# Head pairs side by side on TensorE, in fp16, in an attention and feed-forward kernel on eight cores

## The chip, the cores and the metric

One Trainium2 chip; all 8 cores run the same program, each on its own sequence of the batch. The metric is the device time in microseconds of the slowest core. TensorE is called PE, VectorE DVE, ScalarE ACT, GpSimd POOL, and SyncE, which issues the DMAs, SP.

## The reference

Per core x is [1024, 256] in fp32. A transformer block and a gated feed-forward follow, each with a residual sum and a layer norm:

```python
q, k, v = heads(xn @ Wq + bq), heads(xn @ Wk + bk), heads(xn @ Wv + bv)   # 16 heads of 16
q, k = apply_rope(q), apply_rope(k)
scores = einsum('bhid,bhjd->bhij', q, k) / sqrt(16)
probs = softmax(scores * mask + (1 - mask) * -1e9)                        # causal
x = layernorm(x + x + einsum('bhij,bhjd->bhid', probs, v) @ Wo + bo)
xr, xk = mu_r * x + (1 - mu_r) * x_prev, mu_k * x + (1 - mu_k) * x_prev
x = layernorm(x + x + sigmoid(xr @ W_r) * (square(relu(xk @ W_k)) @ W_v))
```

## The kernel before

**Beginning.** x is normalised, turned by PE (`turn`), and multiplied by Wk and Wq in two halves of 512 tokens (`project`). DVE multiplies by the rotary tables (`products`, L663) and combines (`rotate`, L669 and L670). Each of q and k is cut into three bf16 parts (`high`, `middle`, `low`), written to DRAM and read back by SP as a stack: 6 products of parts times 16 dimensions are 96 rows, one slice of it for each of the 16 heads (`q_st`, `k_st`). `load_stacks` reads one half of the tokens for one group of four heads.

**Two passes.** The work is cut into 12 stages: 4 groups of heads for tokens 0 to 511, 512 to 767 and 768 to 1023. The first pass (steps `max`, PE at L1047) makes the scores by query into one of three PSUM banks, and DVE takes the row's maximum from it: off the diagonal with `tensor_reduce` (L734), on it with a custom instruction that adds the causal mask and takes the maximum (L731). The maxima of a stage are merged (L746), cut into three bf16 parts on DVE (`split`, L758 to L763), turned by PE (`mturn`), copied by DVE (`mrow`), written to DRAM and read back into three more rows of the q stack (`mwrite`, `mload`). The second pass (`weights`, PE at L1075) makes scores minus maximum by key, with 99 rows, ACT takes the exponential (L914), POOL zeroes the part above the diagonal (`cut`), and PE sums values (`pv`, L1097: four heads at once, in 32 columns of the array each). `osum`, `oturn`, `onorm` bring a stage's sum back to rows by token and divide.

**Feed-forward.** Five steps of 2, 2, 2, 1 and 1 tiles of 128 tokens run `aturn` to `out`. Each has four dense fp32 products (L986, L1144) in the bank DENSE, and two layer norms: moments on DVE, `rdev` on POOL, the scaling on DVE.

**Order.** `attention_order` plays the whole program through with costs and due times when the kernel is built, and gives one list, `STEPS`. Each engine walks it and does its own kind of step, so each engine's order is fixed and it waits in place. Semaphores tell when a bank is filled and when it is read.

## Time and profile before

| | us |
|---|---|
| median of 3 runs (lowest to highest) | 240.06 (239.29 to 240.37) |
| the profiled execution's span, slowest core | 238.1 |
| spans of the eight cores | 230.1 to 238.1 |
| PE busy | 204.2 (86%) |
| DVE busy | 173.7 (73%) |
| ACT busy | 111.3 (47%) |
| POOL busy | 70.1 (29%) |
| moved by DMA | 16.58 MB |

The profiled execution is known by its span alone, 238.1 us from the first to the last instruction; the runs' median lies 2.0 us above it. Busy time counts the time in which an engine has an instruction in work; for PE the ends are modelled, so a busy PE isn't one that streams all the time. A timeline row gives start, length, engine and line; "x8" means that eight instructions are merged in it.

### The profile page before, as it was taken

The numbers are of one execution on the slowest core, as the hardware profiler recorded it, in microseconds if no ns is written. First come the engines' busy times: TensorE is split into PE (matmuls) and PEld (weight loads), VectorE is DVE, ScalarE is ACT, GpSimd is POOL, SyncE is SP. The second block draws the span as 40 slices with busy tenths as digits, with TensorE's granted clock in tenths as the row PEclk, the third lists the DMA queues.
The fourth block names the chain that finished last, engine by engine and source line by source line (L and its number), as shares of the span: only waits on it lengthen the run. The fifth ranks groups of instructions, "written<-read, shape, count | busy, mean of one in ns | idle before, by whom it ended". The sixth has DMA issues, their size and how long they took to land.

```text
span 238.1 us, 4422 instructions; the slowest of 8 cores (230.1 to 238.1 us)
## 1 busy us (share of the span) xinstructions
PE 204.2 (86%) x1454; PEld 113.4 (48%) x1454; DVE 173.7 (73%) x548; ACT 111.3 (47%) x218; POOL 70.1 (29%) x100
## 2 busy tenths in 40 slices
PE   7499881997798499799999999999999999979680
PEld 7454431662223155344454456445545666457660
DVE  0675998489968379998998888997887704544833
ACT  2030752153153266383675545666566587633120
POOL 2360629638024135623410202420120302302102
PEclk9857996599659689999999999999999999999677
DMA  5991568997299900000000000000000010100011
GB/s 151 291 199 37 188 211 169 194 216 260 90 176 180 180 8 5 3 5 2 1 5 3 3 0 6 0 3 2 0 5 0 5 45 0 48 0 3 0 44 44
DMA packets 17183, 16.58 MB, mean 70 GB/s; under 512 B 1816, under 2 KB 16649, under 8 KB 17161
## 3 DMA queue, kind: packets, MB, share of 16 engines
q1 hardware_dynamic: 17161, 16.30, 29.0%
q8 instruction: 12, 0.20, 0.4%
q14 instruction: 10, 0.08, 0.1%
HBM read 10.33 MB, written 5.87 MB: 68 GB/s over the span
## 4 chain that ended last, share of the span: by engine, by line
PE 54%; DVE 25%; DMA 9%; issue 5%; ACT 2%; SPq 2%; POOL 2%; POOLq 0%; DVEq 0%; ACTq 0%
PE bank L1097 12%; PE bank L1075 11%; PE bank L1047 10%; PE bank L986 10%; DVE junk L731 5%; DMA max_rows<-mturn 5%; DVE mx L734 4%; PE bank L1144 4%; PE bank L978 2%; DMA x_sb<-in_x 2%; DVE stats L639 2%; DVE mulc L663 1%; DVE rot_k L670 1%; DVE muls L663 1%; DMA q_stack<-max_rows 1%
## 5 line engine op out<-in xcount | busy, mean ns | idle before, releaser
L914 ACT ACTIVATE probs<-bank 128x512 f32<-128x512 f32 (+1 forms) x148 | 76.3, 592 | 43.6 <-PE bank L1075 43.0
L731 DVE CUSTOM_DVE_ANT_0 junk<-bank,causal 128x128 bf16<-128x128 f32 (+3 forms) x128 | 56.3, 485 | 14.6 <-PE bank L1047 14.2
L1047 PE MATMUL bank<-k_stack,q_stack 96*128 96x512 bf16 (+3 forms) x192 | 55.6, 353 | 2.8 <-DVE mx L731 1.6
L1075 PE MATMUL bank<-q_stack,k_stack 99*128 99x256 bf16 (+3 forms) x288 | 50.3, 284 | 4.3 <-DMA q_stack<-max_rows 3.2
L608 POOL TENSOR_SCALAR_AFFINE_SELECT probs<-probs 128x512 f32<-128x512 f32 x32 | 20.4, 645 | 90.4 <-ACT probs L914 90.4
L1097 PE MATMUL bank<-probs,v_padded 128*32 128x256 f32 (+2 forms) x640 | 45.7, 373 | 1.4 <-POOL probs L608 1.1
L734 DVE TENSOR_REDUCE mx<-bank 128x1 f32<-128x512 f32 x64 | 41.5, 683 | 5.6 <-PE bank L1047 5.6
L1075 PEld LDWEIGHTS bank<-q_stack,k_stack 99*128 99x128 bf16 x288 | 24.0, 99 | 26.4 <-issue 10.4
L1047 PEld LDWEIGHTS bank<-k_stack,q_stack 96*128 96x128 bf16 x192 | 17.9, 103 | 28.8 <-issue 14.7
L1097 PEld LDWEIGHTS bank<-probs,v_padded 128*32 128x32 f32 x640 | 14.3, 109 | 19.7 <-issue 16.7
L986 PE MATMUL bank<-w_v,xnT 128*128 128x256 f32 x32 | 10.7, 465 | 6.8 <-ACT v_padded L876 5.2
L531 POOL TENSOR_SCALAR vare<-mv 128x2 f32<-128x2 f32 (+2 forms) x12 | 2.3, 192 | 42.9 <-DVE mv L644 42.7
L923 ACT ACTIVATE osum<-bank 128x256 f32<-128x256 f32 (+1 forms) x12 | 5.5, 455 | 18.9 <-PE bank L1097 18.9
L834 DVE SCALAR_TENSOR_TENSOR z<-r_sb,bank 128x512 f32<-128x512 f32 (+1 forms) x5 | 2.9, 579 | 13.2 <-PE bank L986 13.2
L986 PEld LDWEIGHTS bank<-w_v,xnT 128*128 128x128 f32 x32 | 6.6, 229 | 10.6 <-issue 7.5
L1144 PE MATMUL bank<-xk,w_kk 128*128 128x256 f32 (+1 forms) x40 | 9.7, 406 | 2.1 <-DVE xk L823 2.1
L978 PE MATMUL bank<-xnT,w_k 128*128 128x512 f32 x16 | 9.6, 758 | 1.1 <-ACT xnT L858 1.1
L731 DVE DVE_READ_ACCUMULATOR2_ANT mx<- 128x1 f32 x128 | 10.5, 82 | 0.0
L1144 PEld LDWEIGHTS bank<-xk,w_kk 128*128 128x128 f32 x40 | 7.9, 245 | 3.0 <-DVE xk L823 2.5
L986 PE MATMUL bank<-w_r,xr 128*128 128x256 f32 x32 | 8.9, 428 | 0.0
L534 POOL TENSOR_TENSOR rdev<-vare,exponent 128x2 f32<-128x2 f32 (+2 forms) x12 | 8.5, 705 | 1.0
L864 ACT ACTIVATE parts_k<-rot_k 128x512 bf16<-128x512 f32 x4 | 2.5, 630 | 12.8 <-DVE rot_k L669 10.6
(93 smaller groups left out, 247.9 us busy)
## 6 DMA issues: line engine op xcount, KB each, us to landing
k_stack<-k_parts SPq DMA_DIRECT2D x8, 384.0 KB, 7.5
k_parts<-parts_k SPq DMA_DIRECT2D x4, 384.0 KB, 7.1
q_parts<-parts_q SPq DMA_DIRECT2D x6, 256.0 KB, 2.3
q_stack<-q_parts SPq DMA_DIRECT2D x8, 192.0 KB, 7.7
x_sb<-in_x SPq DMA_DIRECT2D x2, 512.0 KB, 6.6
k_parts<-parts_k SPq DMA_DIRECT2D x4, 256.0 KB, 4.8
q_stack<-q_parts SPq DMA_DIRECT2D x8, 128.0 KB, 8.1
out<-zo SPq DMA_DIRECT2D x3, 256.0 KB, 2.2
```

The costliest lines, as they stand in the source:

```text
L534: pool.tensor_tensor(rdev[:, n, 0:tiles], vare[:, n, 0:tiles], exponent[:, 0:tiles], ALU.pow)\
L608: pool.affine_select(out=tile, in_=tile, compare_op=ALU.is_ge, fill=0.0, base=0, pattern=[[0, HG], [1, P]], channel_multiplier=-1).then_in ...
L731: ins = dve.tensor_tensor_reduce(junk[:, slot, k * w:(k + 1) * w], scores, causal[:, CH - w:], 1.0, LOWEST, ALU.add, ALU.max, dst)
L734: ins = dve.tensor_reduce(dst, scores, AX.X, ALU.max)
L914: act.activation(probs[:, U % RING, heads[0]:heads[-1] + 1, 0:w], banks[S2_BANKS[i % N2]][:, 0:w * len(heads)] .rearrange("p (h t) -> p h ...
L923: act.activation(osum[:, n % 2, 0:w], banks[ACC][:, 0:w], ACT.Identity).then_inc(s_osum, 1)
L978: ins = pe.matmul(bank[:, :], w_sb[n][:, k, c * P:(c + 1) * P], xnT[:, u, k, :], start=(k == 0), stop=(k == KC - 1))
L986: ins = pe.matmul(bank[:, t * D:(t + 1) * D], src[:, k, t * P:(t + 1) * P], w_sb[w][:, k, :], start=(k == 0), stop=(k == KC - 1))
L1047: ins = pe.matmul(banks[S1_BANKS[slot]][:, k * w:(k + 1) * w], q_st[0:STACK, g * HG + h, t * P:(t + 1) * P], k_st[0:STACK, g * HG + h, hal ...
L1075: ins = pe.matmul(banks[S2_BANKS[i % N2]][:, k * w:(k + 1) * w], k_st[0:STACK + SHIFT, g * HG + h, j * P:(j + 1) * P], q_st[0:STACK + SHIF ...
L1097: ins = pe.matmul(banks[ACC][VW * h:VW * (h + 1), o + part * w:o + (part + 1) * w], v_pad[:, j, g * HG + h, :], probs[:, U % RING, h, part ...
L1144: ins = pe.matmul(bank[:, m * width(e):(m + 1) * width(e)], w_sb["kk"][:, k, m * P:(m + 1) * P], turned(xk, e)[:, k, :], start=(k == 0), s ...
```

## The change

What it does, by parts:

- **Parts and stacks.** q and k are cut into two fp16 parts, of which three products are kept: 48 rows. Even heads lie in partitions 0 to 47, odd heads in 64 to 111 of the same pair's slice. Scales for fp16 are worked out from bounds on the weights (`sum_bounds`, `finish_scales`, with squares on ACT, a product with ones on PE and a root on POOL). The tables of the second half are multiplied by the scales on POOL, ahead of `products`.
- **Scores.** A `max` or `weights` item holds heads of one parity. The list pairs items of opposite parity (`PARTNER`), and PE issues their matmuls in turns. The causal mask of the first pass is added by two small matmuls (L1294 of the changed file), so that DVE has one `tensor_reduce` for each item: 160 in all, 112 of them of 512 columns, 32 of 384, 16 of 256.
- **Maxima.** `split` goes from DVE to POOL with two parts, `mrow` from DVE to ACT, and `mload` copies from SBUF to the stack with no DRAM between.
- **Banks.** `max`, `mturn` and all dense steps share four banks; before, `max` had three and dense steps one until the first pass was over.
- **Feed-forward.** In the first three of five steps the two scalings go from DVE to ACT (POOL makes the shift), and `z` from DVE to POOL.
- **Beginning.** The projections of v all stand ahead of the scores. Transposes that nobody reads stand in PE's waits, and after each item of the first pass ahead of the second pass stand two or four matmuls that nobody reads (`keep_awake`).
- **Order.** The planner is new: it knows the two halves of the array, a cost of changing between kinds of matmul, and a list of preferences for each kind.

PE in the middle of the score passes (L1047 and L1286 are the first pass, L1075 and L1309 the second, L1097 and L1376 the sums, L1110 a transpose); before, and then now:

```order
L1075 MATMUL bank3<-q_stack,k_stack 128x512
L1047 MATMUL bank2<-k_stack,q_stack 128x512
L1047 MATMUL bank0<-k_stack,q_stack 128x256 x2
L1075 MATMUL bank4<-q_stack,k_stack 128x384
L1110 MATMUL bank7<-ident,osum 128x128 x4
L1047 MATMUL bank1<-k_stack,q_stack 128x256 x2
L1075 MATMUL bank5<-q_stack,k_stack 128x384
L1047 MATMUL bank2<-k_stack,q_stack 128x512
```

```order
L1376 MATMUL bank6<-probs,v_padded 32x256 x4
L1286 MATMUL bank7<-k_stack,q_stack 128x512
L1309 MATMUL bank4<-q_stack,k_stack 128x256 x2
L1286 MATMUL bank0<-k_stack,q_stack 128x512
L1309 MATMUL bank5<-q_stack,k_stack 128x256 x2
L1376 MATMUL bank6<-probs,v_padded 32x256 x4
L1286 MATMUL bank1<-k_stack,q_stack 128x128
L1309 MATMUL bank3<-q_stack,k_stack 128x256
L1286 MATMUL bank1<-k_stack,q_stack 128x128
```

Before, each score matmul stood alone on 96 or 99 rows of the array. Now first and second pass alternate, on 48 and 50 rows of different halves.

DVE in the beginning, from the middle of the first half's q on; before, and then now:

```order
L663 SCALAR_TENSOR_TENSOR mulc<-bank4,col,cos_sb 128x512
L663 SCALAR_TENSOR_TENSOR muls<-bank4,col,sin_sb 128x512
L669 TENSOR_TENSOR rot_q<-mulc,muls 128x512
L670 TENSOR_TENSOR rot_q<-muls,mulc 128x512
L691 TENSOR_TENSOR rest_q<-rot_q,parts_q 128x512 x2
L696 TENSOR_TENSOR parts_q<-rest_q,parts_q 128x512 x2
L663 SCALAR_TENSOR_TENSOR mulc<-bank0,col,cos_sb 128x512
L663 SCALAR_TENSOR_TENSOR muls<-bank0,col,sin_sb 128x512
L663 SCALAR_TENSOR_TENSOR mulc<-bank1,col,cos_sb 128x512
```

```order
L830 TENSOR_TENSOR rot_q<-mulc,muls 128x512
L831 TENSOR_TENSOR rot_q<-muls,mulc 128x512
L839 SCALAR_TENSOR_TENSOR parts_k<-rot_k,scale,parts_k 128x512 x2
L839 SCALAR_TENSOR_TENSOR parts_q<-rot_q,scale,parts_q 128x512 x2
L824 SCALAR_TENSOR_TENSOR mulc<-bank0,col,late_cos_k 128x512
L824 SCALAR_TENSOR_TENSOR muls<-bank0,col,late_sin_k 128x512
L824 SCALAR_TENSOR_TENSOR mulc<-bank1,col,late_cos_k 128x512
L824 SCALAR_TENSOR_TENSOR muls<-bank1,col,late_sin_k 128x512
L830 TENSOR_TENSOR rot_k<-mulc,muls 128x512
L831 TENSOR_TENSOR rot_k<-muls,mulc 128x512
L824 SCALAR_TENSOR_TENSOR mulc<-bank3,col,late_cos_q 128x512
L824 SCALAR_TENSOR_TENSOR muls<-bank3,col,late_sin_q 128x512
```

The subtraction for a middle part is gone, the low part of k has come to DVE, and the second half's q now follows on DVE as well, where POOL had it.

SP around the maxima of the second stage (`max_rows` is DRAM; a load of a stack's group is four rows here and there); before, and then now:

```order
L461 DMA q_stack<-q_parts 16x4x512
L498 DMA max_rows<-mturn 48x128
L457 DMA k_stack<-k_parts 96x4x512
L461 DMA q_stack<-q_parts 48x4x512
L461 DMA q_stack<-q_parts 32x4x512
L461 DMA q_stack<-q_parts 16x4x512
L503 DMA q_stack<-max_rows 3x4x512
```

```order
L584 DMA k_stack<-k_parts 48x2x512
L584 DMA q_stack<-q_parts 48x2x512
L623 DMA q_stack<-mturn 2x2x512 x2
L584 DMA k_stack<-k_parts 48x2x512
L584 DMA q_stack<-q_parts 48x2x512
L584 DMA k_stack<-k_parts 48x2x512
```

The write to DRAM and the read back, with loads between them, became one pair of copies, and a load of a group moves half the bytes.

The core of the diff:

```diff
-QPART = (0, 1, 2, 0, 1, 0)
-KPART = (0, 0, 0, 1, 1, 2)
...
+QPART = (0, 0, 1)
+KPART = (0, 1, 0)
...
-S1_BANKS, S2_BANKS, ACC, DENSE = (0, 1, 2), (3, 4, 5), 6, 7
...
+S1_BANKS, S2_BANKS, ACC, DENSE = (0, 1, 2, 7), (3, 4, 5), 6, 7
...
+WARM, WARM_LOADED, WARM_TURNED, WARM_STACKS = 20, 28, 7, 5
...
+ORDER = {"S": ("12!", "T", "22!", "1!", "2!", "11!", "D!", "P", "12", "D"),
...
-S1_SLOT = slots(("max", "mturn"), N1)
...
+S1_SLOT = slots(("max", "mturn", *READ_BY), N1)
...
                     elif kind == "mload":
...
-                        sp.wait_ge(s_mwrite[n], 16)
-                        sp.dma_start(q_st[STACK:STACK + SHIFT, g * HG:(g + 1) * HG, t0 * P:t1 * P],
-                                     m_dram[n, 0:SHIFT * HG * (t1 - t0)]
...
+                        sp.wait_ge(s1_read[slot], use + 1)
+                        for odd in range(2):
+                            sp.dma_start(q_st[odd * HALF + STACK:odd * HALF + STACK + SHIFT, g * GP:(g + 1) * GP, t0 * P:t1 * P],
+                                         mturn[odd * SHIFT * GP:(odd + 1) * SHIFT * GP, n % 2, 0:(t1 - t0) * P])\
+                              .then_inc(s_mload[n], 16)
                     elif kind == "out":
                         e = step[1]
...
+                pool.wait_ge(s_table[1], 32)
+                for n in "kq":
+                    sigma = scale[:, 0:1] if n == "q" else scale[:, 1:2]
+                    for table, dst in ((cos_sb, late_cos[n]), (sin_sb, late_sin[n])):
+                        pool.tensor_tensor(dst[:, :], table[:, tokens(1)], sigma.to_broadcast([P, CH]), ALU.mult)\
+                            .then_inc(s_latetable, 1)
...
+                    elif kind == "split":
...
+                        highest = mhigh[:, n % 2, 0:m] if t0 >= CT else mx[:, n % 2, 0, 0:m]
+                        pool.tensor_scalar(mnegative[:, 0:m], highest, -MSCALE, 1.0, ALU.mult, ALU.mult).then_inc(s_negative, 1)
+                        pool.wait_ge(s_negative, n + 1)
+                        part = mparts[:, 0:2 * m].rearrange("p (t o s h) -> p o s h t", o=2, s=SHIFT, h=GP)
+                        whole = mnegative[:, 0:m].rearrange("p (o h t) -> p o h t", o=2, h=GP)
+                        pool.tensor_copy(part[:, :, 0], whole).then_inc(s_mhighpart, 1)
+                        pool.wait_ge(s_mhighpart, n + 1)
+                        pool.tensor_tensor(part[:, :, 1], whole, part[:, :, 0], ALU.subtract).then_inc(s_split, 1)
...
+                                      ALU.bitwise_and).then_inc(s_scalestep, 1)
+                    dve.wait_ge(s_scalestep, 2)
+                    dve.reciprocal(ratio[:, :], scale[:, 0:1]).then_inc(s_scalestep, 1)
+                    dve.wait_ge(s_scalestep, 3)
+                    dve.tensor_scalar(scale[:, 1:2], ratio[:, :], DH ** -0.5, 1.0, ALU.mult, ALU.mult).then_inc(s_scale, 1)
...
-                dve.wait_ge(s_rest["k"], 2)
+                dve.wait_ge(s_low["k"], 2)
                 rotate("k", 1)
...
+                dve.wait_ge(s_latetable, 4)
+                dve.wait_ge(s_rot["k"], 4)
+                products("q", 1, 0)
+                products("q", 1, 1)
+                dve.wait_ge(s_high["q"], 2)
+                dve.wait_ge(s_low["q"], 2)
+                rotate("q", 1)
...
-                            scores = bank[:, k * w:(k + 1) * w]
...
-                                ins = dve.tensor_tensor_reduce(junk[:, slot, k * w:(k + 1) * w], scores, causal[:, CH - w:],
-                                                               1.0, LOWEST, ALU.add, ALU.max, dst)
-                            else:
-                                ins = dve.tensor_reduce(dst, scores, AX.X, ALU.max)
...
+                        dve.tensor_reduce(mx[:, n % 2, half, at:at + tiles * (number - 1) + 1:tiles],
+                                          bank[:, 0:number * w].rearrange("p (h w) -> p h w", h=number), AX.X, ALU.max)\
+                           .then_inc(s1_read[slot], 1)
...
+                def normalise(norm, i, src, dst, tiles, shifts, done):
+                    n = norm + i
+                    act.wait_ge(s_shift, shifts)
+                    for t in range(tiles):
+                        ins = act.activation(dst[:, t, :], src[:, t, :], ACT.Identity, bias=shift[:, n, t:t + 1],
+                                             scale=rdev[:, n, t:t + 1])
+                    ins.then_inc(done, 1)
...
+                    elif kind == "mrow":
...
+                        act.activation(mturn[:, n % 2, 0:w], banks[S1_BANKS[slot]][0:MROWS, 0:w // 2].bitcast(F16),
+                                       ACT.Identity).then_inc(s1_read[slot], 1)
...
-                for _ in range(WARM):
-                    pe.transpose(banks[S2_BANKS[2]][:, 0:P], ident[:, :], ident[:, :])
...
+                unread(WARM)
+                pe.wait_ge(s_x[0], 16)
+                pe.wait_ge(s_x[1], 16)
+                unread(WARM_LOADED)
                 turn(0)
+                unread(WARM_TURNED)
+                pe.wait_ge(s_xnT, KC)
+                pe.wait_ge(s_w["k"], 16)
+                for c in range(2):
+                    project("k", 0, c)
...
+                unread(WARM_STACKS)
...
+                def first_scores(step, k):
+                    n, i = step[1:]
+                    t, half, heads, w, diagonal = ITEMS[n][i]
+                    slot, _ = S1_SLOT[step]
+                    number, base = len(heads), heads[0] % 2 * HALF
+                    if k < number:
+                        pair = STAGES[n][2] * GP + heads[k] // 2
+                        ins = pe.matmul(banks[S1_BANKS[slot]][:, k * w:(k + 1) * w],
+                                        q_st[base:base + STACK, pair, t * P:(t + 1) * P],
+                                        k_st[base:base + STACK, pair, half * CH:half * CH + w],
+                                        start=(k == 0), stop=(not diagonal), skip_group_check=True)
+                    else:
+                        j = k - number
+                        area = banks[S1_BANKS[slot]][:, 0:number * w].rearrange("p (h w) -> p h w", h=number)
+                        ins = pe.matmul(area[:, :, w - P + j * HALF:w], mask[base:base + HALF, 0, j, :],
+                                        mask[base:base + HALF, 1, j, j * HALF:].unsqueeze(1)
+                                        .to_broadcast([HALF, number, P - j * HALF]),
+                                        start=False, stop=(j == 1), skip_group_check=True)
+                    if k == matmuls(step) - 1:
...
+                def second_scores(step, k):
...
+                    ins = pe.matmul(banks[S2_BANKS[slot]][:, k * w:(k + 1) * w],
+                                    k_st[base:base + STACK + SHIFT, pair, j * P:(j + 1) * P],
+                                    q_st[base:base + STACK + SHIFT, pair, t0 * P + o:t1 * P], start=True, stop=True)
+                    if k == len(heads) - 1:
+                        ins.then_inc(s2_filled[slot], 1)
...
+                def keep_awake():
+                    for base, bank in ((0, S2_BANKS[2]), (HALF, ACC)):
+                        ins = pe.matmul(banks[bank][:, :], q_st[base:base + STACK, 0, 0:P], k_st[base:base + STACK, 0, 0:CH],
+                                        start=True, stop=True, skip_group_check=True)
...
+                        also = PARTNER.get(step)
+                        open_scores(step)
+                        for k in range(max(matmuls(step), matmuls(also) if also else 0)):
+                            if k < matmuls(step):
+                                scores(step, k)
+                            if also and k == 0:
+                                begun.add(also)
+                                open_scores(also)
+                            if also and k < matmuls(also):
+                                scores(also, k)
+                        if max(STEPS.index(s) for s in (step, also or step)) < SECOND_PASS and kind == "max":
+                            for _ in range(2 if also else 1):
+                                keep_awake()
```

## Rows read from the trace of the kernel before

**Rows 1.** First line of the page and of its part 1.

```profile
span 238.1 us, 4422 instructions; the slowest of 8 cores (230.1 to 238.1 us)
...
PE 204.2 (86%) x1454; PEld 113.4 (48%) x1454; DVE 173.7 (73%) x548; ACT 111.3 (47%) x218; POOL 70.1 (29%) x100
```

**Rows 2.** Busy time by stretch: start:end, length, then each engine, clock, DMA, GB/s.

```profile
45.10:210.00 164.90, 153.47 (x1276) 78.44 (x1274) 130.76 (x460) 92.57 (x183) 43.63 (x61) 0.94 0.22 48
84.00:103.00 19.00, 17.41 (x167) 8.55 (x166) 17.80 (x55) 10.87 (x24) 9.54 (x12) 0.96 0.02 4
103.00:200.00 97.00, 95.26 (x858) 51.01 (x855) 77.62 (x244) 60.85 (x120) 19.00 (x30) 1.00 0.02 5
60.00:80.00 20.00, 15.08 (x94) 5.36 (x92) 15.12 (x76) 6.19 (x12) 4.81 (x6) 0.71 0.83 152
210.00:238.20 28.20, 17.69 (x74) 14.55 (x74) 14.52 (x43) 5.89 (x14) 3.85 (x10) 0.83 0.06 19
```

**Rows 3.** Timeline of the beginning: start, length, engine, instruction, in brackets the wait.

```profile
12.54 1.57 ACT L858 ACTIVATE xnT<-bank,col 128x512 f32<-128x512 f32 x2 [10.25 <-PE bank L966]
...
16.07 5.92 PE L978 MATMUL bank<-xnT,w_k 128*128 128x512 f32 x8
...
19.98 0.75 DVE L663 SCALAR_TENSOR_TENSOR mulc<-bank,col,cos_sb 128x512 f32<-128x512 f32 x1 [1.79 <-PE bank L978]
...
21.83 3.60 PE L978 MATMUL bank<-xnT,w_q 128*128 128x512 f32 x8
...
23.48 0.69 DVE L669 TENSOR_TENSOR rot_k<-mulc,muls 128x512 f32<-128x512 f32 x1
...
29.75 2.24 DVE L691 TENSOR_TENSOR rest_q<-rot_q,parts_q 128x512 f32<-128x512 f32 x2
...
32.08 1.29 DVE L696 TENSOR_TENSOR parts_q<-rest_q,parts_q 128x512 bf16<-128x512 f32 x2
...
38.16 2.83 DVE L670 TENSOR_TENSOR rot_k<-muls,mulc 128x512 f32<-128x512 f32 x1
...
43.47 0.15 PEld L1047 LDWEIGHTS bank<-k_stack,q_stack 96*128 96x128 bf16 x1
...
45.11 0.29 DVE L731 CUSTOM_DVE_ANT_0 junk<-bank,causal 128x128 bf16<-128x128 f32 x1 [4.13 <-PE bank L1047]
```

**Rows 4.** Timeline of SP and PE, 67 to 82 us: the maxima's way.

```profile
67.75 0.42 SPq L498 DMA_DIRECT2D max_rows<-mturn  x1
...
77.31 0.71 SPq L503 DMA_DIRECT2D q_stack<-max_rows  x1
...
80.67 1.04 PE L1075 MATMUL bank<-q_stack,k_stack 99*128 99x512 bf16 x2 [3.21 <-DMA q_stack<-max_rows]
```

**Rows 5.** Timeline of DVE: three maxima back to back.

```profile
90.47 1.87 DVE L734 TENSOR_REDUCE mx<-bank 128x1 f32<-128x512 f32 x3
```

**Rows 6.** Timeline of PE, 115 to 203 us: scores, weighted sums, dense.

```profile
115.56 0.39 PE L1047 MATMUL bank<-k_stack,q_stack 96*128 96x512 bf16 x1
115.87 0.64 PE L1097 MATMUL bank<-probs,v_padded 128*32 128x256 f32 x8
...
118.24 0.38 PE L1075 MATMUL bank<-q_stack,k_stack 99*128 99x256 bf16 x2
118.46 0.38 PE L1047 MATMUL bank<-k_stack,q_stack 96*128 96x512 bf16 x1
...
201.06 1.89 PE L986 MATMUL bank<-w_o,atT 128*128 128x256 f32 x8
```

**Rows 7.** Timeline of the end, 208 us on.

```profile
208.91 1.07 PE L1097 MATMUL bank<-probs,v_padded 128*32 128x256 f32 x16
...
222.48 3.85 PE L1144 MATMUL bank<-xk,w_kk 128*128 128x128 f32 x16 [1.62 <-DVE xk L823]
```

**Rows 8.** A group of DVE: shapes, count, busy us, mean ns, idle before.

```profile
L823 DVE SCALAR_TENSOR_TENSOR xk<-dx,col,y1T 128x256 f32<-128x256 f32 x6 | 3.0, 542 | 0.0
```

**Rows 9.** Timeline of ACT: four exponentials back to back.

```profile
204.32 2.06 ACT L914 ACTIVATE probs<-bank 128x512 f32<-128x512 f32 x4 [2.19 <-PE bank L1075]
```

979 lines of the change are left out of this document (564 added, 415 removed).

## The prediction

> **What bounds the kernel now.** I read the page's head first: the span is 238.1 us, PE has 204.2 us of work in it and DVE 173.7 [rows 1]. I make the sum against this span; the runs' median of 240.06 lies 2.0 us above it, and I add 2.0 at the end.
>
> Then busy time by stretch [rows 2], with three phases cut at the first maximum, 45.1, and at the end of the last weighted sum, 210.0 [rows 3, 7]. Phase A is the beginning, 45.1 us. Phase B, the two score passes, is 164.9 us. Phase C, the end, is 28.1 us. In B's long middle, 103 to 200, PE is busy 95.3 of 97 us and DVE 77.6: PE is the bound. In 84 to 103 DVE is busy 17.8 of 19.0. Around 60 to 80 neither is full: PE and DVE have 15.1 of 20 each, PEclk is 0.71 and the DMA share 0.83.
>
> The timelines say why. In A, the last low part of q is made at 33.37 (32.08 + 1.29), and PE gets the first stack at 43.47 [rows 3]. Later, the second stage's maxima go to DRAM behind stack loads: written at 67.75, read back at 77.31, and the second pass goes on at 80.67 [rows 4].
>
> **Phase A.** Three changes lie on its path.
> The bias product no longer stands ahead of Wk. xnT is out at 14.11, and `project` starts at about 14.2, not 16.07 [rows 3]. Wk's eight matmuls took 5.92 us and Wq's 3.60, the low clock against the high one for part of the time. DVE's first product began 3.9 us after the start of Wk. With PE kept busy ahead, it should begin 2.0 to 3.9 us after 14.2; I take 2.5, so 16.7 for 19.98: 3.3 us earlier.
> From there to q's low part DVE took 13.4 us. It loses the 2.2 us of L691 and the wait of 0.8 behind ACT ahead of it, and gains two low parts of k at 0.69 or more and five tiny steps for the scales at some 0.25: 13.0, so 29.7.
> The stack needed 10.1 us from there (33.37 to 43.47). A load has half the bytes; with all of it for landings it would stay 10.1, with all of it for bytes 5. I take 7.5, so PE could start at 37.2. But DVE now has all of the second half's products ahead of the first maximum: eight at 0.70 (5.6 us) and four combinations. Such a combination took 0.69 alone and 2.83 while POOL worked on two tensors [rows 3]. I take 1.2, as POOL's tables are done by then; together 10.4. So DVE, not the stack, sets the first maximum: 29.7 + 10.4 = 40. The bounds are 37 (the stack) and 46 (every combination at 2.8).
>
> **Phase B, PE.** A 512-column score matmul takes 0.22 at the high clock (118.24 to 118.46). The 73,728 columns of each pass are 144 such, 31.7 us each. The change adds 128 mask matmuls of 192 columns in the mean, 10.2 us. If two halves run at once, these 73.6 us become 36.8. A sum piece is 0.43 (two take 1.07 against 0.64 for one [rows 6, 7]); 72 piece equivalents make 31. From a 512-column score to a sum is 0.31 instead of 0.22, so changing between the two kinds costs some 0.1 [rows 6]. There were 132 such changes and there are 182 in the new list, 18 us. 40 of these are between half-array scores and dense steps, of which the old trace has none; they cost between nothing and 0.1, and I take 0.1, as the kinds differ in the rows used. The Trainium skill, TensorEngine Tiling, Key Properties, says that a change of tiling mode drains TensorE; by that all 182 cost, and without it the sum would be 4 us of PE work less, about 1 us of time.
> A dense product of two tiles is 1.75 (8 in 1.89, overlapped ends off) [rows 6]; nine lie in B, 16 us; small transposes 7. PE's sum for B is 109 us, against 153.5 busy before.
>
> **Phase B, DVE.** Three maxima in a row take 1.87, so one of 512 columns is 0.60 [rows 5]; 112 of them, 32 at three quarters and 16 at half, with some fixed time, make 88 us. The columns are the same 73,728 as before, so DVE gains little on the maxima themselves. It gains by what leaves: `split`, `mrow`, and two scalings and `z` for six tiles. Ahead of the last maximum the new list also has eight `onorm`, seven merges and the y, moments and xk of two feed-forward steps; with xk's four at 0.54 [rows 8] and the rest at 0.2 to 0.7 these are 11. DVE needs 99 us up to the last maximum.
>
> **Phase B, ACT and POOL.** Four exponentials take 2.06 [rows 9], so 120 full ones, 16 of three quarters and 24 of half make 75; with sums, layer norms, `mrow` and feed-forward 100 us, from the first weights, about 52, on. POOL comes to some 60, its 4 to 5 us of `split` steps hidden behind the next stage's maxima. Neither is the bound: ACT has 123 us of room until B ends at 175. If its steps came later than 75, or its work grew by over 23 us, PE would wait for it in the last stretch.
>
> **Phase B, the sum.** The best stretch before, with DVE nearly the bound, had it 0.94 busy; with three engines tied together I take 0.92: 99 / 0.92 = 107.5 up to the last maximum. After it the list has, up to the last sum, 29 second-pass items (3.2), 16 pieces (6.6), seven dense products (12.1), transposes (1.3) and 35 changes (3.5): 27 us of PE, at the 0.98 of rows 2, 27.6. So B is 135, for 164.9. The gap at 77 to 81 goes, as the copy no longer makes two trips and its queue holds half the bytes; this is inside the 107.5.
>
> **Phase C.** The same dense steps in nearly the same order. 222.48 shows 16 short matmuls in 3.85 with PEclk 0.83 in the phase [rows 2, 7]. The new list has the last three steps' products closer together. I take 26, between 24 and 28.
>
> **Sum.** 40 + 135 + 26 = 201; with 2.0, **203 us**.
>
> **The rivals.**
> *Tighter.* The engines interleave better (0.97 instead of 0.92 gives 5.5 us less), the start comes at 38, the end takes 24: 203 - 5.5 - 2 - 2 = 193. For it: with a fourth bank DVE should wait less for scores, as at its first maximum [rows 3]. Against it: every chain of a maximum now crosses POOL, PE, ACT and SP.
> *The halves don't run at once.* PE's sum in B is then 109 + 36.8 = 146, at 0.98 149, and in the first 12 us of B it has only half its time's worth of work, 6 more: 155, in all 40 + 155 + 26 + 2 = 223. For it: no row before shows two score matmuls at once. Against it: a dense fp32 product of 256 columns takes 0.44 (four of them, shown as eight instructions, in 1.75), and the four matmuls of a sum piece, of 256 columns each in strips of their own, take 0.43 together: strips of the array do run at once. The Trainium skill, TensorE: Matmul & The Clock Gate, Part 3, gives 3.07 for four row strips; two would by that give perhaps 1.5, an estimate, with PE's sum at 120 and the time at some 204.
> *The beginning and the stacks give nothing.* The first maximum stays at 45 because combinations and POOL's tables block each other, and POOL's `split` is held up behind x2 and cuts: 5 + 3 more, 211.
> *The clock drops (slower).* PE is no longer full: 109 of 135 us. In 60 to 80, at 15.1 of 20, the clock was 0.71, and in 84 to 103, at 17.4 of 19, 0.96 [rows 2]. If the clock falls to its lower level of 1.2 GHz over a share s of the 91 us of streaming, PE's sum is 109 + 91 s. B must reach 172 for the whole to be 240; less the 6 us above and the 0.98, that is s = 0.6. At s = 1 the time would be 40 + 210 + 26 + 2 = 278. Against it: in 60 to 80 PE had stood still for 3.2 us in one piece [rows 4], and the new list leaves it no such hole.
> *It doesn't do what it says* (pairs rarely formed): the list pairs 318 of its 320 score items, so this case has no chance of its own.
>
> **Chances.** The forecast, 197 to 210: 0.52. Tighter, 190 to 197: 0.17. The beginning and the stacks give nothing, 208 to 214: 0.10. No overlap or half of it, 212 to 225: 0.10. The clock: 0.04 for s below 0.6, from 215 to 239, and 0.04 for slower. Below 190, by something I don't see: 0.03. The range of 8 in 10 is 191 to 220; it leaves out the edges of the second and fourth case and the clock's. Within 0.5% (1.2 us), about what a measurement of this kernel can tell from no change: 0.01; slower by more 0.04, faster by more 0.95.
>
> **What would show each step.** In the new profile: the first maximum (L909 of the changed file) at 37 to 43. Score matmuls of opposite halves starting within a few hundredths of each other, and 512 columns still 0.22 a pair. DVE 0.9 busy from the first to the last maximum, with the PE clock near 1.00 there. Second-pass items from about 52 on, with no hole of 3 us behind a copy of maxima. A last stretch of about 28 us after the last maximum with PE full. Wrong would be: PE above 0.95 busy while DVE waits for first-pass scores (the halves don't overlap), a clock column of 6 and 7 in the middle, DVE steps with two SBUF inputs stretched to 2 us and more, or ACT as the engine that PE waits for.

## The result and the profile after

The changed kernel takes 0.809 of the time of before (95% interval 0.806 to 0.812): 194.1 us against 240.2, 46 us less. The forecast was 203 us in a range of 191 to 220, so its sign and range held, and its value was 9 us too high; 194.1 lies outside the 197 to 210 to which the forecast gave 0.52. The profiled execution has a span of 192.7 us, 1.7 below its own time. In one of the changed kernel's four executions (216.0 us) the cores of one die ran at clocks of 0.81 to 0.84; the ratios compare executions without such cores, the medians count all.

The head of the page after, against [rows 1], with the granted clock's row from part 2:

```profile
span 192.7 us, 4878 instructions; the slowest of 8 cores (190.7 to 192.7 us)
...
PE 175.5 (91%) x1744; PEld 103.0 (53%) x1744; DVE 145.0 (75%) x315; ACT 119.9 (62%) x256; POOL 76.6 (40%) x157
...
PEclk9999999999999999999999999999999996999997
```

PE has more instructions and 29 us less busy time, DVE 29 us less.

Busy time by stretch, cut at the first maximum, the end of the last maximum, and the end of the last weighted sum (start:end, length, then PE, PEld, DVE, ACT, POOL, clock, DMA share, GB/s):

```profile
0.00:38.20 38.20, 34.25 (x159) 24.03 (x161) 25.84 (x54) 15.52 (x34) 16.76 (x38) 1.00 0.64 170
38.20:139.30 101.10, 98.46 (x1270) 51.48 (x1266) 98.02 (x198) 76.15 (x165) 43.37 (x86) 1.00 0.17 41
139.30:169.30 30.00, 27.98 (x244) 15.45 (x242) 8.33 (x27) 20.57 (x42) 9.18 (x20) 0.94 0.06 19
169.30:192.70 23.40, 14.81 (x78) 12.08 (x78) 12.84 (x39) 7.63 (x18) 7.28 (x14) 0.95 0.07 23
```

Phase A went from 45.1 to 38.2 us, B from 164.9 to 131.1, C from 28.1 to 23.4. In the second row PE and DVE are both 0.97 busy, and the clock is at its upper level, 2.4 GHz. The same row cut in two, where the second pass starts:

```profile
38.20:50.70 12.50, 11.29 (x139) 6.58 (x134) 12.38 (x24) 1.31 (x3) 4.44 (x7) 1.00 0.76 189
50.70:139.30 88.60, 87.17 (x1131) 44.91 (x1132) 85.64 (x175) 74.84 (x162) 38.93 (x79) 1.00 0.09 21
```

In the first 12.5 us DVE is busy 12.4. Which of the two sets the 88.6 us can't be read from it; the experiments say.

Timeline of the beginning, against [rows 3] (start, length, engine, instruction, in brackets the wait):

```profile
12.74 3.70 PE L1151 MATMUL bank<-xnT,w_k 128*128 128x512 f32 x8 [0.40 <-ACT xnT L1004]
...
14.84 0.75 DVE L824 SCALAR_TENSOR_TENSOR mulc<-bank,col,cos_sb 128x512 f32<-128x512 f32 x1 [1.89 <-PE bank L1151]
...
23.53 1.52 DVE L831 TENSOR_TENSOR rot_q<-muls,mulc 128x512 f32<-128x512 f32 x1
24.98 1.79 DVE L839 SCALAR_TENSOR_TENSOR parts_k<-rot_k,scale,parts_k 128x512 f16<-128x512 f32 x2
26.70 1.40 DVE L839 SCALAR_TENSOR_TENSOR parts_q<-rot_q,scale,parts_q 128x512 f16<-128x512 f32 x2
28.02 0.73 DVE L824 SCALAR_TENSOR_TENSOR mulc<-bank,col,late_cos_k 128x512 f32<-128x512 f32 x1
...
35.12 0.69 DVE L830 TENSOR_TENSOR rot_q<-mulc,muls 128x512 f32<-128x512 f32 x1
35.73 0.68 DVE L831 TENSOR_TENSOR rot_q<-muls,mulc 128x512 f32<-128x512 f32 x1
38.15 2.14 DVE L909 TENSOR_REDUCE mx<-bank 128x2 f32<-128x256 f32 x4 [1.74 <-PE bank L1294]
```

DVE is through with its products at 36.4 and waits 1.74 us for scores. A combination beside no work of POOL took 0.69, the one at 23.53, beside a table of POOL, 1.52.

Timeline of PE inside the passes, against [rows 6]:

```profile
100.12 0.64 PE L1376 MATMUL bank<-probs,v_padded 128*32 128x256 f32 x8
100.70 0.39 PE L1286 MATMUL bank<-k_stack,q_stack 48*128 48x512 f16 x1
100.70 0.44 PE L1309 MATMUL bank<-q_stack,k_stack 50*128 50x256 f16 x3
100.93 0.38 PE L1286 MATMUL bank<-k_stack,q_stack 48*128 48x512 f16 x1
```

A first-pass item in one half and a second-pass item in the other start together at 100.70, and the next score of the first half starts 0.23 later. From the sum at 100.12 to the pair are 0.58 us, of which the piece itself is 0.43.

Two groups of part 5's kind: the maxima with their waits, and the unread score pairs of `keep_awake`:

```profile
L909 DVE TENSOR_REDUCE mx<-bank 128x1 f32<-128x512 f32 (+3 forms) x160 | 89.6, 626 | 4.0 <-PE bank L1294 2.2 <-PE bank L1286 1.4
...
L1323 PE MATMUL bank<-k_stack,q_stack 48*128 48x512 f16 x52 | 9.6, 375 | 0.0
```

In all of the program the maxima waited 4.0 us.

### The profile page after: what moved, and what is told of

It is laid out like the page before. It is cut to its first block, busy times and chain, and to the rows that moved or that the text cites. A ratio compares the mean times of both kernels' runs of the same rounds, so it can differ in the third digit from the quotient of the medians.

```text
span 192.7 us, 4878 instructions; the slowest of 8 cores (190.7 to 192.7 us)
## 1 busy us (share of the span) xinstructions
PE 175.5 (91%) x1744; PEld 103.0 (53%) x1744; DVE 145.0 (75%) x315; ACT 119.9 (62%) x256; POOL 76.6 (40%) x157
## 4 chain that ended last, share of the span: by engine, by line
PE 61%; DVE 22%; POOL 5%; issue 4%; ACT 2%; DMA 2%; POOLq 0%; SPq 0%; DVEq 0%; ACTq 0%
DVE mx L909 17%; PE bank L1376 15%; PE bank L1159 12%; PE bank L1286 8%; PE bank L1151 7%; PE bank L1309 6%; PE bank L1419 3%; DMA x_sb<-in_x 2%; PE bank L1385 2%; POOL rdev L654 2%; DVE stats L799 2%; POOL z L771 2%; PE bank L1294 2%; PE bank L1397 1%; PE bank L1410 1%
## 5 line engine op out<-in xcount | busy, mean ns | idle before, releaser
L1072 ACT ACTIVATE probs<-bank 128x512 f32<-128x512 f32 (+2 forms) x160 | 79.5, 555 | 26.1 <-PE bank L1309 25.1
L909 DVE TENSOR_REDUCE mx<-bank 128x1 f32<-128x512 f32 (+3 forms) x160 | 89.6, 626 | 4.0 <-PE bank L1294 2.2
L1286 PE MATMUL bank<-k_stack,q_stack 48*128 48x512 f16 (+3 forms) x192 | 48.6, 328 | 2.5 <-DVE mx L909 0.8
L1376 PE MATMUL bank<-probs,v_padded 128*32 128x256 f32 (+2 forms) x640 | 46.5, 372 | 2.0 <-POOL probs L733 0.8
L1309 PE MATMUL bank<-q_stack,k_stack 50*128 50x256 f16 (+3 forms) x288 | 46.7, 276 | 0.2 <-issue 0.2
L1286 PEld LDWEIGHTS bank<-k_stack,q_stack 48*128 48x128 f16 x192 | 15.7, 93 | 31.4 <-issue 15.7
L1294 PE MATMUL bank<-mask 64*128 64x128 f16 (+1 forms) x192 | 22.8, 216 | 0.0
L1376 PEld LDWEIGHTS bank<-probs,v_padded 128*32 128x32 f32 x640 | 14.1, 108 | 14.3 <-issue 11.4
L1309 PEld LDWEIGHTS bank<-q_stack,k_stack 50*128 50x128 f16 x288 | 16.0, 94 | 6.2 <-issue 5.9
L1294 PEld LDWEIGHTS bank<-mask 64*128 64x128 f16 x192 | 15.1, 95 | 2.6
L1177 PE MATMUL bank<-ident 128*128 128x128 f32 x60 | 9.2, 322 | 2.2 <-POOL ident L678 1.6
L1323 PE MATMUL bank<-k_stack,q_stack 48*128 48x512 f16 x52 | 9.6, 375 | 0.0
```

The lines of the kernel that those rows point to most:

```text
L909: dve.tensor_reduce(mx[:, n % 2, half, at:at + tiles * (number - 1) + 1:tiles], bank[:, 0:number * w].rearrange("p (h w) -> p h w", h=numb ...
L1072: act.activation(probs[:, U % RING, heads[0]:heads[-1] + 1:2, 0:w], banks[S2_BANKS[slot]][:, 0:w * len(heads)] .rearrange("p (h t) -> p h ...
L1177: pe.transpose(banks[S2_BANKS[2]][:, 0:P], ident[:, :], ident[:, :])
L1286: ins = pe.matmul(banks[S1_BANKS[slot]][:, k * w:(k + 1) * w], q_st[base:base + STACK, pair, t * P:(t + 1) * P], k_st[base:base + STACK, p ...
L1294: ins = pe.matmul(area[:, :, w - P + j * HALF:w], mask[base:base + HALF, 0, j, :], mask[base:base + HALF, 1, j, j * HALF:].unsqueeze(1) .t ...
L1309: ins = pe.matmul(banks[S2_BANKS[slot]][:, k * w:(k + 1) * w], k_st[base:base + STACK + SHIFT, pair, j * P:(j + 1) * P], q_st[base:base + ...
```

## The experiments

All are edits of the changed kernel. The table has the phases of each profiled execution, cut in the same way; "up to the last maximum" starts at the first, "last stretch" ends with the last weighted sum. They are those of the slowest core, but of core 4 for `one_half` and `three_banks`.

| run | median us | ratio to before (95%) | to first maximum | up to the last maximum | last stretch | end |
|---|---|---|---|---|---|---|
| changed kernel | 194.1 | 0.809 (0.806 to 0.812) | 38.2 | 101.1 | 30.0 | 23.4 |
| after_again | 194.3 | 0.810 (0.805 to 0.815) | 38.6 | 101.2 | 28.9 | 24.6 |
| one_half | 223.3, see below | none | 37.0 | 126.0 | 31.1 | 23.4 |
| half_max | 190.5 | 0.795 (0.790 to 0.800) | 38.5 | 96.0 | 29.9 | 24.2 |
| no_mask | 196.1 | 0.818 (0.815 to 0.822) | 39.7 | 102.1 | 28.7 | 23.6 |
| tiny_full | 213.5 | 0.889 (0.882 to 0.896) | 38.6 | 119.0 | 29.9 | 24.3 |
| tiny_half | 195.2 | 0.814 (0.810 to 0.819) | 37.7 | 101.9 | 29.2 | 24.7 |
| three_banks | 228 to 232 | none | 38.6 | 140.0 | 17.8 | 26.0 |
| max_by_dram | 199.2 | 0.828 (0.824 to 0.832) | 38.2 | 106.2 | 29.1 | 23.4 |
| no_warm | 200.1 | 0.836 (0.831 to 0.841) | 41.5 | 103.8 | 28.9 | 23.4 |
| no_awake | 197.1 | 0.823 (0.820 to 0.826) | 38.6 | 104.1 | 28.9 | 23.4 |
| fewer_changes | 197.9 | 0.827 (0.824 to 0.829) | 37.9 | 111.3 | 22.7 | 24.4 |
| fewer_no_mask | 203.0 | 0.849 (0.845 to 0.852) | 37.4 | 113.7 | 20.8 | 27.2 |

**The changed kernel again** (`after_again`, no edit).

> The changed kernel unchanged, as the one to compare with on this chip: 194, between 193 and 197. In the runs without unread work and without the mask the granted clock was 0.92 and 0.97 between the first and the last maximum, here 1.00 at the first look; if chips differ in it, this run shows it too.

It came out at 194.3, with the clock at 1.00 up to the last sum. The stretch up to the last maximum is 101.0 to 101.2 us on every core in both profiles; the first maximum comes at 37.0 to 38.6, depending on the core. So 1 us in phase A or C is no finding.

**Do the halves run at once?** (`one_half`)

```
-                    number, base = len(heads), heads[0] % 2 * HALF
+                    number, base = len(heads), 0
...
-                    base, pair = heads[k] % 2 * HALF, g * GP + heads[k] // 2
+                    base, pair = 0, g * GP + heads[k] // 2
```

> The matmuls of both parities read rows 0 to 49 of the stacks, so the odd heads' scores and weights are made from the even heads' rows: wrong values for them, the same number of matmuls, columns and waits, but never two halves of the array at once. If the halves do run at once in the changed kernel (the forecast's step), 36.8 us come back to TensorE between the first maximum and the last sum: TensorE's 126 us there become 163, and at 0.97 busy the 131 us become 168: 231 us (225 to 240) for 194. If they ran one after the other anyway, 194.

In five of its six executions one or two cores, not always the same, took 266 to 273 us at a mean clock of 0.77 to 0.79, and the rest 217 to 229; the sixth had none, and 223.3, where 231 (225 to 240) was expected. The profiled one has core 7 at 266.6 us, with the clock at its lower level, 1.2 GHz, and PE busy throughout:

```profile
60.00:150.00 90.00, 90.00 (x515) 37.72 (x508) 43.70 (x77) 36.13 (x71) 24.84 (x46) 0.50 0.04 10
```

Core 4 of the same execution, which had no such stretch:

```profile
37.00:163.00 126.00, 125.60 (x1267) 66.50 (x1265) 102.29 (x198) 78.85 (x163) 42.97 (x86) 1.00 0.11 31
50.90:163.00 112.10, 111.85 (x1127) 58.66 (x1127) 89.29 (x174) 77.51 (x160) 38.36 (x79) 1.00 0.06 16
163.00:194.10 31.10, 29.93 (x248) 17.99 (x246) 8.41 (x27) 21.26 (x44) 9.80 (x21) 1.00 0.06 19
```

B is 157.1 us instead of 131.1, with PE full (125.6 of 126.0); the other six undisturbed cores have the same 157. So the halves do run at once, and this is worth 26 us of B. That is less than the 36.8 us of the forecast, which halved all columns. The two sides of a pair are of unequal length, and only the shorter runs beside the other: counted in the changed kernel's list these are 32.5 us at 0.22 for 512 columns, 26.0 of them in the stretch of the second row.

**What sets the time up to the last maximum?** (`half_max`, `no_mask`)

```
half_max:
-                                          bank[:, 0:number * w].rearrange("p (h w) -> p h w", h=number), AX.X, ALU.max)\
+                                          bank[:, 0:number * w].rearrange("p (h w) -> p h w", h=number)[:, :, 0:w // 2],
+                                          AX.X, ALU.max)\
no_mask:
-                        return len(heads) + 2 * diagonal
+                        return len(heads)
...
-                                        start=(k == 0), stop=(not diagonal), skip_group_check=True)
+                                        start=(k == 0), stop=True, skip_group_check=True)
```

> Each maximum of the first pass reads only the first half of its columns (a wrong maximum for some rows, everything else the same). DVE loses some 0.25 us in each of 160 maxima, 40 us in all. If DVE's work sets the time up to the last maximum, the 101 us from first to last maximum fall to where TensorE sets them: the run with all scores in one half had 126 us there with TensorE full, less 30 for the columns that then ran alone, so 96; 189 us in all, down to 185. If TensorE sets them now, or the order's own waits do: 193 to 195. If TensorE's clock falls in the gaps: 195 or more.

> The mask's 128 small matmuls of the first pass are left out, so the maxima include later keys of the same tile; the order is unchanged. TensorE loses some 10 us between the first and the last maximum, DVE nothing. If DVE sets that part: 101 us become 99 to 101, and the whole 192 to 194. If TensorE sets it: 101 become 92, and the whole 185.

```profile
38.50:134.50 96.00, 94.41 (x1267) 50.98 (x1262) 65.27 (x198) 74.91 (x162) 42.87 (x85) 1.00 0.16 42
48.40:134.50 86.10, 84.66 (x1127) 43.64 (x1127) 56.95 (x172) 73.54 (x159) 37.95 (x77) 1.00 0.09 23
```

The first row is `half_max` up to the last maximum, the second its part from the second pass on. With 33 us less on DVE (65.3 busy for 98.0) the stretch is 96.0 us instead of 101.1: the value foreseen. Half of the gain, 2.6 us, lies ahead of the second pass (9.9 for 12.5), where DVE set the time. From there on it is 86.1 us for 88.6, and `one_half` exceeds it by 26.0, just the columns that ran alone. So PE needs 86.1 us there and DVE 85.6, and the kernel takes 88.6. No single bound sets that part: the two are equal, with 2.5 us of waits on top. Halving the maxima gives 4 us in all and no more.

`no_mask` takes work off PE, and DVE's work stays, 97.6 us. The 10 us are columns; as the halves run at once, they are 5 to 7 us of PE's time by the list. 192 to 194 us or 185 were expected and 196.1 came; on the slowest core the stretch is 102.1. Two windows of it:

```profile
50.00:56.00 6.00, 5.43 (x41) 1.67 (x36) 6.00 (x13) 3.74 (x8) 1.37 (x4) 0.82 0.38 112
56.00:62.00 6.00, 6.00 (x67) 2.52 (x60) 3.75 (x8) 2.98 (x7) 2.54 (x6) 0.61 0.24 67
```

PE's clock fell there, while in the changed kernel the same two windows are at 1.00. Five of the eight cores had no such fall. Their stretch, here core 5's, is 99.3 to 99.8 us:

```profile
38.00:137.70 99.70, 95.44 (x1083) 42.63 (x1079) 97.39 (x197) 76.19 (x165) 43.68 (x86) 1.00 0.15 41
```

So without the mask the stretch is 1.4 us shorter at an undisturbed clock, within the 99 to 101 expected if DVE sets it; from the second pass on it gains 1.0 us, so relief of either engine gains a little there. The three cores whose clock fell lose it again. 1.5 of the slowest core's 2 us lie ahead of the first maximum, where its clock was 0.93 and 0.85 between 20 and 36 us.

**What does a change of shape cost?** (`tiny_full`, `tiny_half`) Ahead of each pair after the second pass's start:

```
tiny_full:
+                            pe.matmul(used[:, 0:2], ident16[:, :], ident16[:, 0:2], start=True, stop=True,
+                                      skip_group_check=True)
tiny_half:
+                            pe.matmul(used[:, 0:2], ident16[low:low + STACK, :], ident16[low:low + STACK, 0:2], start=True, stop=True,
+                                      skip_group_check=True)
```

> Ahead of each of 146 score pairs stands one matmul of two columns over all 128 rows, whose result the pair overwrites. In 68 places both neighbours are half-array scores, so 136 changes between the two shapes are added. At the 0.1 us of a change that the forecast took these are 14 us, with the matmuls themselves 17: TensorE needs 113 for the 101 us up to the last maximum, and the whole comes to 204 to 208. If a change costs nothing, only the small matmuls count, 3 to 5 us of TensorE: 194 to 196.

> The control to the run with full-array small matmuls: the same 146 of two columns, over 48 rows of the half that the pair begins with, so no change of shape is added. 194 to 196 either way.

Timeline of PE in `tiny_full`:

```profile
99.89 0.64 PE L1382 MATMUL bank<-probs,v_padded 128*32 128x256 f32 x8
100.46 0.18 PE L1343 MATMUL bank<-ident 128*128 128x2 f16 x1
100.57 0.28 PE L1286 MATMUL bank<-k_stack,q_stack 48*128 48x256 f16 x1
```

and in `tiny_half`:

```profile
99.82 0.64 PE L1382 MATMUL bank<-probs,v_padded 128*32 128x256 f32 x8
100.39 0.17 PE L1343 MATMUL bank<-ident 48*128 48x2 f16 x1
100.40 0.28 PE L1309 MATMUL bank<-q_stack,k_stack 50*128 50x256 f16 x1
```

The small matmul over all 128 rows puts the pair 0.11 us later, the one of the pair's own shape 0.01. The same place, 132 times ahead of the last maximum, made 119.0 of 101.1 us in one run and 101.9 in the other. The expectation, 204 to 208 us, missed the 213.5 that came, as it counted wrongly: a sum works in 32-column strips, a shape of its own, so a full-array matmul between a sum and a pair adds a change too. By the list it is two changes in 68 places, one in the 54 behind a sum and none in the 10 behind a full-array matmul, 190 in all. From the second pass on the stretch is 106.4 us, 20.3 above the 86.1 that PE needs: 0.107 us each, near the timeline's 0.11. The Trainium skill, TensorEngine Tiling, Key Properties, says that changing the tiling mode, not just the tile, drains TensorE; these two runs agree, with 0.11 against 0.01 us.

**The fourth bank** (`three_banks`), with the order worked out anew:

```
-S1_BANKS, S2_BANKS, ACC, DENSE = (0, 1, 2, 7), (3, 4, 5), 6, 7
+S1_BANKS, S2_BANKS, ACC, DENSE = (0, 1, 2), (3, 4, 5), 6, 7
```

> Three banks for the first pass and the dense steps instead of four, with the order worked out anew for three. The forecast took DVE 0.92 busy up to the last maximum, the trace shows 0.97. If the fourth bank is what makes the difference, DVE is back at 0.92 and the part from first to last maximum takes 106 to 107 us instead of 101: 199 to 200 us. If the order alone does it, 194 to 195. If TensorE at 0.97 were the bound, the banks would not matter either: 194.

The stretch and the maxima's group (core 4 for the first, core 2 for the second):

```profile
38.60:178.60 140.00, 125.72 (x1385) 64.33 (x1384) 107.39 (x215) 85.14 (x182) 49.01 (x97) 0.98 0.12 31
```

```profile
L909 DVE TENSOR_REDUCE mx<-bank 128x1 f32<-128x512 f32 (+3 forms) x160 | 93.0, 631 | 33.8 <-PE bank L1294 18.2 <-PE bank L1286 15.0
```

Both numbers expected were far too small. The maxima wait 33.8 us for scores instead of 4.0, DVE is 0.77 busy, and B is 157.8 us, 27 more. In the shared banks stand not only scores but all dense steps and turned maxima. The first pass's matmuls waited for DVE to empty a bank 53 times, 18.9 us in all, for 36 times and 12.2 us in the changed kernel, and a pair's partner waits in the same queue. The new list also has only 150 pairs and puts more other work ahead of the last maximum (215 DVE instructions in it for 198), so bank and order are one effect here; they were not separated. Its cores differ by 6 to 9 us in every execution, so its time is given as a range.

**The maxima's way** (`max_by_dram`): a write to DRAM, a wait for it, and two reads in place of two direct copies.

```
+                        sp.dma_start(m_dram[n, :, 0:(t1 - t0) * P], mturn[:, n % 2, 0:(t1 - t0) * P])\
+                          .then_inc(s_mwrite[n], 16)
+                        sp.wait_ge(s_mwrite[n], 16)
                         for odd in range(2):
...
-                                         mturn[odd * SHIFT * GP:(odd + 1) * SHIFT * GP, n % 2, 0:(t1 - t0) * P])\
+                                         m_dram[n, odd * SHIFT * GP:(odd + 1) * SHIFT * GP, 0:(t1 - t0) * P])\
```

> The maxima go to DRAM and come back, as before the change, instead of straight into the stack; the order is unchanged, which reckons with the short way. Each of twelve stages waits 2 us longer for its maximum rows. If the next stage's first pass covers them: 194 to 195. If second-pass items stand in TensorE's queue waiting for the rows, ahead of first-pass ones: up to 2 us for each of the stages, 200 to 215.

Timeline, 53 to 62 us:

```profile
54.95 0.46 SPq L624 DMA_DIRECT2D max_rows<-mturn  x1
58.16 1.23 SPq L628 DMA_DIRECT2D q_stack<-max_rows  x2
```

```profile
60.78 0.39 PE L1314 MATMUL bank<-q_stack,k_stack 50*128 50x512 f16 x1 [2.51 <-DMA q_stack<-max_rows]
```

```profile
61.27 1.29 DVE L914 TENSOR_REDUCE mx<-bank 128x2 f32<-128x512 f32 x2 [3.01 <-PE bank L1299]
```

This is the hole of [rows 4] again: written at 54.95, read back from 58.16, PE held 2.51 us and DVE 3.01 behind it. PE's waits for these rows are 4.5 us in five places, 3.7 of them in three places up to 76 us, and the stretch is 5.1 us longer. This is the slowest core; on the others the stretch is 102.7 to 105.3 us, 1.5 to 4 longer. So with this order the detour costs the kernel's time 4 to 5 us and a core in the middle 2, between the two values expected: stages of the beginning pay, the later ones are covered.

**The clock of the beginning** (`no_warm`, `no_awake`)

```
no_warm:
-WARM, WARM_LOADED, WARM_TURNED, WARM_STACKS = 20, 28, 7, 5
+WARM, WARM_LOADED, WARM_TURNED, WARM_STACKS = 0, 0, 0, 0
no_warm and no_awake:
-                            for _ in range(2 if also else 1):
+                            for _ in range(0):
```

> Without the 60 unread transposes and without the pairs that keep TensorE busy between the first maxima. If they give the clock of the beginning: Wk's matmuls 5.9 us again instead of 3.7, the first product 1.2 to 2.5 us later, the first maximum at 40 to 41, and 196 to 198 us in all. If the beginning hangs on DVE, ACT and the DMAs anyway: first maximum within 0.5 us of 38.2 and 194. If they stand in the way (they write a bank that others wait for): 193.

> The 60 unread transposes stay, only the unread score pairs between the first maxima are left out. In the run without both, the first maximum came 3 us later and the part up to the last maximum took 2.7 us more at a granted clock of 0.92. If the unread pairs are what keeps the clock there: first maximum at 38.5, then 103 to 104 us, 196 to 197. If they do nothing: 194.

Windows of `no_awake`:

```profile
38.00:44.00 6.00, 4.73 (x49) 2.26 (x48) 5.44 (x11) 1.34 (x3) 2.14 (x2) 0.97 1.12 245
44.00:50.00 6.00, 5.48 (x42) 2.49 (x37) 5.50 (x12) 0.59 (x1) 2.91 (x5) 0.50 0.23 80
50.00:56.00 6.00, 5.75 (x50) 3.63 (x49) 5.76 (x12) 4.02 (x8) 1.37 (x4) 0.50 0.38 111
56.00:62.00 6.00, 6.00 (x72) 3.26 (x64) 3.18 (x7) 2.89 (x6) 2.63 (x6) 0.61 0.22 66
```

After a window in which PE was busy 4.73 of 6 us, the clock is at 0.50, the lower level, for the next two, and is back at 1.00 from 62 us on, after PE was busy all of 56 to 62. With the 26 unread pairs, 0.22 us each, it stays at 1.00, and they are worth 3 us, as expected. The 60 unread transposes ahead of the first maximum are worth another 3, all in phase A (41.5 for 38.6). Wk's matmuls in `no_warm`:

```profile
13.11 6.01 PE L1151 MATMUL bank<-xnT,w_k 128*128 128x512 f32 x8 [0.87 <-ACT xnT L1004]
```

They took 3.70 in the changed kernel and 5.92 before, and DVE's first product comes at 17.01 instead of 14.84. That this is the lower clock is argued from their length; the profile's clock reads 1.00 there. 196 to 198 us were expected for `no_warm`, and 200.1 came.

**Fewer changes** (`fewer_changes`, `fewer_no_mask`): an attempt at a faster version, by the planner alone.

```
-HUNGRY, STARVED, PATIENCE = 1.1, 0.27, 4.3
+HUNGRY, STARVED, PATIENCE = 1.3, 0.2, 2
-         "P": ("T", "12!", "11!", "P", "22!", "D!", "1!", "12", "D", "2!"),
+         "P": ("T", "P", "12!", "11!", "22!", "D!", "1!", "12", "D", "2!"),
-                at = max(at, max(array) + 0.105)
+                at = max(at, max(array) + 0.12)
```

`fewer_no_mask` has thresholds of its own, 1.5, 0.27 and 6, keeps the 0.105, shares the new preference after a sum, and leaves out the mask as `no_mask` does.

> The planner's thresholds and its preference after a sum are set so that the new order has 135 changes between half-array scores and other matmuls instead of 171, with the same 159 pairs. The two runs with small matmuls priced a change at (119.0 - 96.0 - 4) / 136 = 0.14 us, so TensorE has 5 us less to do, 4 of them ahead of the last maximum. DVE is 0.97 busy there, so at most 3 us of the 101 can go, and about 1 in the last stretch: 190 to 193. If only the order's tuning counts, and another order is a worse one: 195 to 200.

> The mask's 128 small matmuls are left out (the maxima then include later keys of the same tile; the weights of those keys are still cut to zero), and the order is worked out without their cost: 150 changes, 157 pairs, 25 second-pass items after the last maximum instead of 29. TensorE has 10 us less from the mask and 3 from the changes; DVE as much as before. If DVE bounds the time up to the last maximum and TensorE after it: 98 to 101 us and 27 us, 189 to 192. If the freed TensorE only falls idle and its clock drops: 195 or more.

```profile
37.90:149.20 111.30, 105.26 (x1313) 57.78 (x1311) 101.18 (x203) 77.22 (x170) 42.85 (x86) 1.00 0.15 37
```

The expectation missed: 197.9, 4 us slower than the changed kernel. The order takes a second piece of a sum before it turns to scores; PE saves 36 changes, some 4 us, and DVE stands without scores meanwhile: the waits ahead of maxima are 11.1 us instead of 4.0, DVE has 3 us more of work in the stretch (101.2 busy), and it is 0.91 busy. The last stretch is 7 us shorter, B as a whole 2.9 us longer. `fewer_no_mask` missed too, 203.0 for 189 to 192: its B is 134.5, with the clock at 0.88 in its first 23 us, and its end 27.2, at 0.86. No version here beats the changed kernel, except the one that leaves half of the maxima's work out.

## Why the prediction was right, and where it was off

**Phase A, 40 forecast, 38.2 measured.** The first product came at 14.84 for 16.7: xnT was there 1.5 us earlier than taken and Wk's matmuls gave the first product after 2.1 (2.5 taken). q's low part was made at 28.1, 13.3 us later, as the 13.0 said. The second half's products and combinations took 8.4 us instead of 10.4: a combination is 0.69 each, not 1.2, as POOL was done with its tables by 26. So this step failed: DVE did not set the first maximum, it waited 1.74 us for scores. They came 9.6 us after q's low part, near the upper bound of the stack's 5 to 10.1. On all eight cores they follow the last unread transpose, behind v's products, within 0.2 us. The stack's first q load was issued at 32.55, and such loads landed after 3.7 us in the median, some 36.3. This points to PE's own queue, not the stack; no run tests it. The 10.1 us of the kernel before were no pure stack either. Its first scores stood behind a product of v that waited for ACT:

```profile
42.06 2.05 PE L986 MATMUL bank<-w_v,xnT 128*128 128x256 f32 x4 [4.87 <-ACT v_padded L876]
```

**Phase B, DVE.** 99 us were forecast up to the last maximum, 98.0 are there. The work was sized well. That it alone sets the time holds only for the first 12.5 us; from the second pass on PE needs as much, 86.1 against 85.6.

**Phase B, the share of 0.92.** This step failed. With a fourth bank and pairs, DVE was 0.97 busy: 101.1 us for 107.5, 6.4 of the 8.4 us by which the spans differ. The number came from a stretch of the old kernel, whose three banks and serial scores make DVE wait; `three_banks` has 0.77, `fewer_changes` 0.91. The share belongs to the order and the banks, not to DVE.

**Phase B, PE.** This term was mis-sized. 109 us were forecast; `one_half` is 155.5 busy, less the 32.5 that pairs save 123, and `half_max` is 122.0 busy. Of the 13 to 14 missing, 5.7 are the 26 unread pairs of `keep_awake`, which the sum left out, 4.3 the columns that find no equal beside them (32.5 saved, not 36.8), and some 1.3 the 182 changes, at 0.107 instead of 0.1; 2 to 3 stay open. The mechanism, halves at once at 0.22 a pair, was right. That PE's error did so little harm is luck: its 96 up to the last maximum, where 82 were forecast, stay just below DVE's 98. The new profile shows PE above 0.95 busy, which the forecast named as a sign against it only together with DVE waiting for first-pass scores, and DVE waited 4.0 us. The last stretch, where PE sets the time, took 28.9 to 30.0 for 27.6. The two errors in B have opposite signs, -6.4 and +2.4.

**Phase C, 26 forecast, 23.4 measured.** The 16 short matmuls of [rows 7] took 3.85; now the clock is up:

```profile
179.18 1.95 PE L1419 MATMUL bank<-xk,w_kk 128*128 128x128 f32 x16
```

This alone is 1.9 us: the clock is 1.00 here and was 0.50 there. 23.4 lies below the forecast's 24 to 28; the term was mis-sized.

**The rivals.** What came is *Tighter*, 193: the better share, a first maximum at 38, and an end below 24. This rival had a chance of 0.17. *No overlap* was foreseen at 223, and `one_half` has 223.3 in its one execution without a core at the lower clock. In the profiled one it has 157 for B (155 foreseen), 37 to 42 for A (40) and 23.4 for C (26), so part of the agreement is luck. *The beginning and the stacks give nothing* did not happen, and `max_by_dram` prices the part of the maxima's way in it at 4 to 5 us. *The clock*: it stayed at 1.00 where PE was 0.97 busy; but `no_awake`, `no_mask` and five executions of `one_half` show that it was nearer than its chance of 0.08 said. In the last of them PE was 125.6 of 126 us busy on core 4, at 1.00, and other cores with the same program fell to the lower level; what tells them apart is open.

**Where the 45.4 us come from.** Phase A 6.9, B 33.8, C 4.7. Undone one at a time, the parts are worth: halves at once 26, the fourth bank with its order 34 or more, unread work 6, the maxima's way 4 to 5. They add up to more than the gain. B runs against two bounds at once, so a loss on either shows almost in full: of 26.0 us more on PE 23.5 show in `one_half` from the second pass on, of 20.3 in `tiny_full` 17.8. Two parts were not undone. The work that left DVE took its busy time in B from 130.8 to 106.4 us; as DVE needs as much as PE, the new B could not be reached without it, but what it is worth by itself is not shown. Nor is what the smaller stacks and tables give in phase A, beyond the 3 us of the unread transposes.

## What to carry to other kernels

When two engines pass items through a few banks, forecast each engine's work by itself, then ask how many banks stand between them: the busy share came from the banks and the order together, 0.77 with three and an order of its own, 0.91 and 0.97 with four and two orders, and the share of an old stretch didn't foretell it. When work is laid side by side, count what the shorter side of each pair saves, not half of all. Where the profile shows two engines at 0.97, halve the work of one: 4 us gained of 33 removed say how near the second bound is, and that the next gain needs both. Look at all cores before a difference of 1 or 2 us is explained by the slowest. Count what a change adds to keep an engine occupied as work of that engine, and price a rearrangement by what it makes the other engine wait, not by what it saves on its own.

## What the runs showed of the hardware

- A matmul of two columns over all 128 rows ahead of a pair of 48- and 50-row matmuls delays it by 0.11 us, one over 48 rows by 0.01; a sum in 32-column strips is a third shape: from it to either of the two there is a change (0.57 us start to start, 0.43 of it the sum). Over 190 added changes the price is 0.107 us each.
- Less work on PE can cost time: on the slowest core the clock was 0.82 and 0.61 from 50 to 62 us without 128 mask matmuls, and 0.50, 0.50 and 0.61 from 44 to 62 without 26 unread pairs; with both it was 1.00.
- With all scores in one half of the array, PE never idle, one or two cores of eight ran some 90 us of the passes at 1.2 GHz, in five of six executions. With the halves side by side no core did in the two profiles of the changed kernel. That the single half is the cause is not shown.
- DVE's step with two SBUF operands took 0.69 us alone and 0.97 and 1.52 beside POOL's tables, as in [rows 3]. The Trainium skill, GPSIMD Engine Reference, Key points, says that its SBUF interface is shared with VectorE, with contention when a DVE instruction has two SBUF inputs; the trace agrees with those three numbers.
